# Attention scores and maxima from two diagonal 64x64 tiles instead of block-diagonal copies

**Profile.** How to read it: one execution, slowest core, us unless ns; L and a number is a source line. 1 busy time by engine, 2 the same in 40 slices (tenths; PEclk the granted TensorE clock), 3 DMA queues, 4 the chain that set the end, 5 groups by cost and what they waited for, 6 DMA issues and landing times.

```text
span 212.0 us, 6642 instructions; the slowest of 8 cores (208.3 to 212.0 us)
## 1 busy us (share of the span) xinstructions
PE 186.6 (88%) x2642; PEld 160.7 (76%) x2642; DVE 162.7 (77%) x374; ACT 142.8 (67%) x345; POOL 119.3 (56%) x142
## 2 busy tenths in 40 slices
PE   6479978999999869899969995999699799969993
PEld 6379866788889758688859883888588588858782
DVE  0003898667679988999997699679989997999774
ACT  2013896928999979967974795479759956944230
POOL 8900364713223554576567877684777588454642
PEclk9859999999999999999997999799999999999998
DMA  6999400000002521000057500010010002000002
GB/s 118 252 313 327 173 0 3 3 3 0 3 0 82 220 81 74 0 5 5 2 165 257 203 0 3 0 53 6 0 53 3 0 0 54 3 3 0 5 3 56
DMA packets 4606, 13.40 MB, mean 63 GB/s; under 512 B 984, under 2 KB 1504, under 8 KB 4448
## 3 DMA queue, kind: packets, MB, share of 16 engines
q1 hardware_dynamic: 4144, 12.09, 18.1%
q10 hardware_dynamic: 432, 0.88, 1.9%
HBM read 12.67 MB, written 0.30 MB: 61 GB/s over the span
## 4 chain that ended last, share of the span: by engine, by line
PE 65%; DVE 11%; issue 9%; ACT 7%; DMA 5%; POOL 1%; ACTq 0%; POOLq 0%
PE bank L297 26%; PE bank L431 14%; PE bank L461 5%; DMA xpix<-in_pixels 5%; PE bank L416 4%; PE bank L449 4%; PE bank L369 4%; PE bank L429 4%; PE bank L571 3%; DVE rsum L957 2%; ACT QH L691 2%; DVE KP L932 2%; DVE KH L936 2%; DVE rowmax L944 2%; ACT L738 1%
## 5 line engine op out<-in xcount | busy, mean ns | idle before, releaser
L1238 POOL TENSOR_TENSOR maxdiag<-rowmax,ct 128x288 bf16<-128x288 f32 x72 | 48.3, 673 | 60.6 <-DVE rowmax L944 49.5
L752 ACT ACTIVATE probs<-bank 128x288 f32<-128x288 f32 x72 | 29.3, 407 | 30.5 <-PE bank L431 30.0
L431 PE MATMUL bank<-QH,KP 128*128 128x144 f32 x288 | 47.5, 288 | 0.0
L431 PEld LDWEIGHTS bank<-QH,KP 128*128 128x128 f32 x288 | 40.6, 192 | 0.1
L957 DVE RECIPROCAL rsum<-bank 128x144 f32<-128x144 f32 x36 | 37.7, 1047 | 1.3 <-PE bank L449 1.3
L944 DVE TENSOR_REDUCE rowmax<-bank 128x8 f32<-128x288 f32 x72 | 32.3, 451 | 7.6 <-PE bank L416 5.2
L691 ACT ACTIVATE QH<-qk,ct 128x288 f32<-128x288 f32 x72 | 34.2, 530 | 0.1
L416 PE MATMUL bank<-KH,QP 128*128 128x144 bf16 x144 | 21.0, 230 | 11.1 <-issue 10.5
L936 DVE TENSOR_SCALAR KH<-qk,ct 128x288 bf16<-128x288 f32 x72 | 29.4, 470 | 1.0 <-POOL qk L1193 0.7
L297 PE MATMUL bank<-x_hi,w_hi 128*128 128x288 f32 x84 | 29.0, 346 | 0.5 <-ACT sq L765 0.2
L1230 POOL TENSOR_TENSOR w_lo<-wx,w_hi 128x512 fp32r<-128x512 f32 x21 | 26.8, 1279 | 2.2 <-ACT w_hi L723 2.2
(11 more groups left out here) (124 smaller groups left out, 342.3 us busy)
## 6 DMA issues: line engine op xcount, KB each, us to landing
wx<-in_wqkv SPq DMA_DIRECT2D x8, 768.0 KB, 10.0
wo<-in_wout SPq DMA_DIRECT2D x8, 256.0 KB, 8.4
gate_all<-gate_dram SPq DMA_DIRECT2D x1, 1152.0 KB, 9.1
w<-in_w_attn SPq DMA_DIRECT2D x2, 512.0 KB, 12.1
xpix<-in_pixels ACTq DMA_DIRECT2D x1, 432.0 KB, 10.2
tokw<-in_tok_W SPq DMA_DIRECT2D x1, 384.0 KB, 8.6
ct<-in_table SPq DMA_DIRECT2D x1, 376.0 KB, 10.5
xpix<-in_pixels ACTq DMA_DIRECT2D x1, 288.0 KB, 5.6
```

The costliest lines, as they stand in the source:

```text
L431: last = mm(o[:, g * HT:(g + 1) * HT].rearrange("p (h t) -> p h t", t=T), KP[:, s % 2, g, n], QH[:, s % 2, g, :, image(n)], start=False, s ...
L752: act_f(probs[:, k // 2 % 2, n % 2], scb[k % 2][:, 0:NH * T].rearrange("p (h t) -> p h t", t=T), ACT.Exp, scale=HD ** -0.5)\
L1238: g_.tensor_tensor(maxdiag[:, k % 4], rowmax[:, k % 4].unsqueeze(2).to_broadcast([P, NH, T]), const("negdiag").unsqueeze(1).to_broadcast([ ...
```

**Old kernel.**

- median of 3 runs: 214.82 us (213.8 to 215.04)
- the profiled execution: 213.86 us, span 212.0 us on its slowest core
- spans of the eight cores: 208.3 to 212.0 us
- TensorE matmuls busy: 186.6 us (88%), 2642 instructions
- TensorE weight loads: 160.7 us (76%)
- VectorE: 162.7 us (77%)
- ScalarE: 142.8 us (67%)
- GpSimd: 119.3 us (56%)
- mean granted TensorE clock: 0.963 to 0.993 by core

**Task.**

```python
h = patches @ tok_W.T + tok_b                       # 64 images x 36 tokens x 256
h = h + attention(layernorm(h), rotary=True)        # 16 heads of 16, softmax(q k^T / 4) v, w_out
r = relu(layernorm_128(h' @ rW1.T + rb1))           # h' = layernorm(h)
gates = top2(softmax(r @ rW2.T + rb2))              # zero but for two experts a token
for e in range(8):
    q, k, v = h' @ qW[e].T + qb[e], h' @ kW[e].T + kb[e], h' @ vW[e].T + vb[e]
    o = concat(softmax(q_i k_i^T / 4) v_i for the 16 heads i) @ oW[e].T + ob[e]
    out = out + o * gates[:, e]
h = h + out
```

**Change tried.** The block-diagonal `KP` and `QP` are gone. Each of the two products of an image and a chunk becomes two matmuls, one for each slot, on partitions 0 to 63 and 64 to 127, with outputs on partitions of the same half. The maxima read `QB`, a bf16 cast of the queries padded to 64 columns; the scores read the float32 keys as they are, 36 columns. `qk` is split into `qf` and a `kf` with two buffers. The two or four copies of each half become one cast of the queries, and waits for the copies go.

```diff
         rdiag = sb("rdiag", [RT, NT, RT])
         rope_a = sb("rope_a", [P, UNITS, 2, KC, HALF])
         rope_b = sb("rope_b", [P, UNITS, 2, KC, HALF])
-        qk = sb("qk", [P, 2, KC, TOK])
+        qf = sb("qf", [P, KC, TOK])
+        kf = sb("kf", [P, 2, KC, TOK])
 
         QH = sb("QH", [P, 2, KC, HH, TOK])
-        KP = sb("KP", [P, 2, KC, OWN, P])
         KH = sb("KH", [P, 2, KC, HH, TOK], BF16)
-        QP = sb("QP", [P, 2, KC, OWN, P], BF16)
+        QB = sb("QB", [P, 2, KC, OWN, SLOT], BF16)
         VT = sb("VT", [P, KC, PAIRS, 2 * SLOT])
         VP = sb("VP", [P, 2, OWN, NH, HD, 2])
         rowmax = sb("rowmax", [P, 4, NH])
...
 
         turn_bank = lambda s, u: proj[1] if (s, u) == (1, 0) else proj[u]
 
-        def q_blocks(s, k, j):
+        def q_or_k(s, t):
+
+            return kf[:, s % 2] if t else qf[:]
+
+        def q_cast(s, k):
 
             chunks, tokens, images = part_of(s, k)
-            return QP[slot(j), s % 2, chunks, images, positions(j)], qk[slot(j), 0, chunks, tokens].rearrange("p c (a t) -> p c a t", t=T)
-
-        def k_blocks(s, k, j):
-
-            chunks, tokens, images = part_of(s, k)
-            return KP[slot(j), s % 2, chunks, images, positions(j)], qk[slot(j), 1, chunks, tokens].rearrange("p c (a t) -> p c a t", t=T)
+            return QB[:, s % 2, chunks, images, 0:T], qf[:, chunks, tokens].rearrange("p c (a t) -> p c a t", t=T)
 
         def turned_v(s, u, images):
 
...
                     part = UNITS if s >= 2 or n else 1
                     wait(("q_prep", s * UNITS + part), ("k_prep", s * UNITS + part))
                 if s in (1, 2) and n == 0:
-                    wait(("q_blocks_ready", 2 * s))
+                    wait(("q_cast", s))
                 if k >= 2:
                     wait(("max_ready", k - 1))
                 o = maxb[k % 2]
                 for g in range(KC):
-                    last = mm(o[:, g * HT:(g + 1) * HT].rearrange("p (h t) -> p h t", t=T), QP[:, s % 2, g, n], KH[:, s % 2, g, :, image(n)],
-                              start=True, stop=True)
+                    for j in range(2):
+                        last = mm(o[slot(j), g * HT:(g + 1) * HT].rearrange("p (h t) -> p h t", t=T), QB[slot(j), s % 2, g, n],
+                                  KH[slot(j), s % 2, g, :, image(n)], start=True, stop=True)
                 last.then_inc(S["max_mm"], 1)
 
             def scores(s, n):
...
                 if k >= 2:
                     wait(("exp_done", k - 1))
                 wait(("maxdiag_ready", k + 1))
-                if k == 0:
-                    wait(("k_blocks_ready", 1))
                 o = scb[k % 2]
                 mm(o[:, 0:NH * T], same_slot[:], maxdiag[:, k % 4].rearrange("p h t -> p (h t)"), start=True, stop=False)
                 for g in range(KC):
-                    last = mm(o[:, g * HT:(g + 1) * HT].rearrange("p (h t) -> p h t", t=T), KP[:, s % 2, g, n], QH[:, s % 2, g, :, image(n)],
-                              start=False, stop=(g == KC - 1))
+                    for j in range(2):
+                        last = mm(o[positions(j), g * HT:(g + 1) * HT].rearrange("p (h t) -> p h t", t=T), kf[slot(j), s % 2, g, image(n)],
+                                  QH[slot(j), s % 2, g, :, image(n)], start=False, stop=(g == KC - 1))
                 last.then_inc(S["score_done"], 1)
 
             def values(s, p):
...
                 if t == 0 and s >= 2:
 
                     act.wait_ge(S["q_prep"], s * UNITS)
-                    act.wait_ge(S["q_blocks_ready"], 2 if s == 2 else 4)
-                if t:
-
-                    act.wait_ge(S["k_prep"], n + 1 if s < 2 else (s - 1) * UNITS + UNITS)
+                    act.wait_ge(S["q_cast"], 1 if s == 2 else 2)
                 chunks, tokens, _ = part_of(s, k)
                 width = tokens.stop - tokens.start
                 for i, g in enumerate(range(chunks.start, chunks.stop)):
-                    last = act_f(qk[:, t, g, tokens], proj[t][:, i * width:(i + 1) * width], ACT.Identity,
+                    last = act_f(q_or_k(s, t)[:, g, tokens], proj[t][:, i * width:(i + 1) * width], ACT.Identity,
                                  bias=bias[:, s - 1, t, g:g + 1], scale=1.0)
                 last.then_inc(S[("q_kept", "k_kept")[t]], 1)
 
...
                     act.wait_ge(*((S["rope_ready"], 2 * k + 1) if s == 0 else (S["q_kept"], (s - 1) * UNITS + k + 1)))
                 chunks, tokens, _ = part_of(s, k)
                 for hh in heads:
-                    last = act_f(QH[:, s % 2, chunks, hh, tokens], qk[:, 0, chunks, tokens], ACT.Copy, scale=hmask[:, hh:hh + 1])
+                    last = act_f(QH[:, s % 2, chunks, hh, tokens], qf[:, chunks, tokens], ACT.Copy, scale=hmask[:, hh:hh + 1])
                 return last
 
             def prepare_q(s, k, part):
 
-                mask_q(s, k, (2 * part, 2 * part + 1))
-                last = act_f(*q_blocks(s, k, part), ACT.Copy)
+                last = mask_q(s, k, (2 * part, 2 * part + 1))
                 if part == 1:
-                    last.then_inc(S["q_prep"], 1)
+                    act_f(*q_cast(s, k), ACT.Copy).then_inc(S["q_prep"], 1)
 
             def keep_vt(s, k):
 
...
             prepare_q(0, 0, 0)
             prepare_q(0, 0, 1)
             keep_vt(0, 0)
-
-            act.wait_ge(S["rope_ready"], 2)
-            for j in range(2):
-                last = act_f(*k_blocks(0, 0, j), ACT.Copy)
-            last.then_inc(S["k_blocks_ready"], 1)
             copy_v(0, 0)
             prepare_q(0, 1, 0)
             attend(0, {0: [lambda: prepare_q(0, 1, 1)], 1: [lambda: keep_vt(0, 1)],
...
 
                 dve.wait_ge(*((S["rope_ready"], 2 * k + 2) if s == 0 else (S["k_kept"], (s - 1) * UNITS + k + 1)))
                 chunks, tokens, images = part_of(s, k)
-                src = qk[:, 1, chunks, tokens]
-                if (s, k) != (0, 0):
-                    for j in range(2):
-                        v.tensor_copy(*k_blocks(s, k, j))
+                src = kf[:, s % 2, chunks, tokens]
                 if between:
                     between()
                 for hh in range(HH):
...
         def _(pool):
             g_ = nc.gpsimd
 
-            g_.memset(QP[:].rearrange("p b g a n -> p (b g a n)").bitcast(F32), 0.0)
-            g_.memset(KP[:].rearrange("p b g a n -> p (b g a n)"), 0.0).then_inc(S["tiles_ready"], 1)
+            g_.memset(QB[:].rearrange("p b g a n -> p (b g a n)").bitcast(F32), 0.0).then_inc(S["tiles_ready"], 1)
             g_.memset(VT[:], 0.0).then_inc(S["tiles_ready"], 1)
             g_.memset(VP[:], 0.0).then_inc(S["tiles_ready"], 1)
             pool.wait_ge(S["table_loaded"], 16)
...
             def add_rope(u, t):
                 pool.wait_ge(S["rope_a_made"], 2 * u + t + 1)
                 pool.wait_ge(S["rope_b_made"], 2 * u + t + 1)
-                g_.tensor_tensor(qk[:, t, :, half(u)], rope_a[:, u, t], rope_b[:, u, t], ALU.add).then_inc(S["rope_ready"], 1)
+                g_.tensor_tensor(q_or_k(0, t)[:, :, half(u)], rope_a[:, u, t], rope_b[:, u, t], ALU.add).then_inc(S["rope_ready"], 1)
 
             def router_gates():
 
...
                 g_.tensor_tensor(maxdiag[:, k % 4], rowmax[:, k % 4].unsqueeze(2).to_broadcast([P, NH, T]),
                                  const("negdiag").unsqueeze(1).to_broadcast([P, NH, T]), ALU.mult).then_inc(S["maxdiag_ready"], 1)
 
-            def copy_q_blocks(s, k, done):
+            def cast_q(s, k):
 
                 pool.wait_ge(S["q_kept"], (s - 1) * UNITS + k + 1)
-                for j in range(2):
-
-                    g_.tensor_copy(*q_blocks(s, k, j)).then_inc(S["q_blocks_ready"], 1)
-                    pool.wait_ge(S["q_blocks_ready"], done + j + 1)
+                g_.tensor_copy(*q_cast(s, k)).then_inc(S["q_cast"], 1)
 
             add_rope(0, 0)
             add_rope(0, 1)
...
                 split_w(2, t)
 
             pool.wait_ge(S["w_lo_ready"], 3)
-            copy_q_blocks(1, 0, 0)
+            cast_q(1, 0)
             for s in range(1, STEPS):
                 for n in range(OWN):
                     spread_max(s, n)
                     if s == 1 and n == 4:
-                        copy_q_blocks(2, 1, 2)
+                        cast_q(2, 1)
                     if s == 3 and n == 2:
                         router_gates()
                     if s == 4 and n == 2:
```

More of the change, by code:

```diff
@@ L179, in build @@
             "w_hi_ready w_lo_ready x_hi_ready x_lo_ready wo_hi_ready wo_lo_ready o_hi_ready o_lo_ready "
-            "q_done q_kept q_prep q_blocks_ready k_blocks_ready k_done k_kept k_prep vt_done vt_ready v_done v_free_0 v_free_1 "
+            "q_done q_kept q_prep q_cast k_done k_kept k_prep vt_done vt_ready v_done v_free_0 v_free_1 "
             "max_mm max_ready maxdiag_ready score_done exp_done pv_done rsum_ready o_ready "
```

**After the run.** New time over old: 1.0556, so slower.

The changed kernel took 226.69 us (median of 4 runs, 225.34 to 227.09) against 214.62 us: a ratio of 1.0556, interval 1.0501 to 1.0611, some 12 us slower. The profiled execution's slowest core has a span of 224.4 us; the eight lie between 218.8 and 224.4 us.

What follows compares the result with a forecast made beforehand. The prediction took TensorE to bound the later steps, with VectorE leading the early ones. It summed 214.8 - 16 (copies gone) + 22 (shape changes) = 221 us and predicted 220 us, range 202 to 236.

Steps and rivals of the forecast that it cites:

- The direction: Whole kernel: slower by over 1% at chance 0.52, faster by over 1% at 0.40, within 1% at 0.08.
- the cost of a slot: TensorE's changes of array shape: two entries at 0.1, return for L429 0.1, return for projections 0.2 in half the slots; 0.4 us.
- 55 of 72 slots: Slots estimated to lie on the path, each paying 0.4 us for shape changes on TensorE: 22 us.
- Side-by-side tiles: Two diagonal tiles of each product on TensorE run at the same time, as 128x32 tiles do, so streaming stays equal.
- the other case: Diagonal tiles not side by side: L431 doubles by 0.49 us a slot, time passes 240 us; no separate chance given.
- the gain: Removing the KP and QP copies: about 16 us from late-step waits, early steps and clock.
- nearly all of the 10.5 us: Later steps: TensorE's six waits for the next step's prepared queries and keys, nearly all expected back.
- 4 us in the early steps: Early steps, where VectorE leads: KP copies stand with 2% on the chain, about 4 us to be gained.
- 2 us of clock: Without the long holes on TensorE the clock should fall less often, some 2 us gained.
- the price of a copy: VectorE's KP copies: 34 of 599 ns, 20.4 us in all, taken off by the change.
- 2.4 us of copies a step: Preparation of each next step: two copies per half, about 1.2 us, set against waits of 1.7 to 2.6 us.
- The strongest way to the other side: Changes between 128x128 and 64x64 cost under 0.1 us a slot, loads hidden: 203 us; faster by over 1% had chance 0.40.

**Why the prediction was wrong in size.**

**The main cause of the slowdown is that TensorE changes the shape of its array three or four times more in each slot, and pays 0.10 to 0.20 us each time.** The kernel before made maxima, spread, scores and projections all at 128x128, and only the values of every second slot in 128x32 tiles; the changed one goes from 128x128 to 64x64 for the maxima, back to 128x128 for the spread, to 64x36 for the scores, and back for the projections. With only the matmul form put back to 128x128, and the copies still gone, the kernel took 205.4 us instead of 226.7. With the same matmuls merely reordered so that scores and maxima stand together, it took 215.6 us. With the changed kernel's order and the spread also in 64x64 tiles, it took 209.5 us. The price of each border is the difference in time of the group of matmuls behind it, by the chains of these runs:

| border | with it | without it | cost, us |
|---|---|---|---|
| into 64x64 for the maxima | 0.24 | 0.14 | 0.10 |
| into 128x128 for the spread | 0.23 | 0.12 | 0.11 |
| into 64x36 for the scores | 0.61 | 0.49 | 0.12 |
| into 128x128 for the projections | 0.99 | 0.79 | 0.20 |

Eight slots of the first three and three of the last make 2.64 + 0.60 = 3.24 us a step; the late step's matmul time grew by 3.18 us (16.96 to 20.14).

The Trainium skill, TensorEngine Tiling (Array Packing), "Key Properties", says that changing the tiling mode, and not just the tile, drains TensorE. The trace agrees: 0.40 us a slot here, while 64x64 followed by 64x36 cost nothing.

**The direction was forecast rightly, and so was the cost of a slot; the total came out near by luck.** The prediction read 0.20 us from projections behind 128x32 tiles, estimated 0.1 us for each smaller border, and made 0.4 us a slot; measured were 0.40. It took 55 of 72 slots to lie on the path, 22 us in all. The changed kernel is 21.3 us behind the one with whole products (226.7 - 205.4), but this is not 55 slots: matmuls on the chain that ended last grew by about 25 us (79% of 204.1 us to 83% of 224.4 us), some 5 us of that covered waits that the kernel with whole products still had, and a wait for the gates that no term of the sum held added 2.5 us on the slowest core.

**Side-by-side tiles.** The prediction took the two diagonal tiles to run at the same time, and held 240 us ready for the other case. They do: eight 64x36 records take 0.49 us, as four at 128x128 did, once no border stands in front. The same page, "Gotcha 1: PSUM Pressure", says that different row tiles cannot access one PSUM bank simultaneously. Here the two row tiles wrote the two halves of one bank's partitions at full rate, so for that case the measurement decides against the sentence.

**The step that failed is the gain.** The prediction gave the missing copies 16 us: nearly all of the 10.5 us that TensorE waited in front of the next step's maxima, 4 us in the early steps and 2 us of clock. In the kernel with whole products, where the gain stands alone, it was 9 us (214.4 to 205.4): 5.1 us of the wait came back and 5.4 us were left. The other 4 us are as much as was forecast for the early steps, though no run took these alone, and none shows the 2 us of clock. With 16 us for the 9 the forecast came to 220 us, a slowdown of 5 us where 12 were measured.

The term was mis-sized in the price of a copy. The prediction took the mean of 599 ns, but a copy that meets nothing takes 0.29 us (least, median and longest in ns):

```profile
L932 DVE COPY KP<-qk x34: 292/612/1378, 30.2 to 185.3; 64x288 f32<-64x288 f32 x34
```

Thirty-four at 0.29 us are 10 us, not 20.4. In the late steps the longer copy of each pair, 0.69 us (at 185.28 us), runs beside GpSimd's spread of 0.67 us (at 185.13 us). Such time did not go away with the copies: the key masks behind them took it over. These take 0.36 us alone, but 1.53 us where one meets GpSimd's subtraction of 1.48 us, and their total rose from 29.4 to 40.6 us. This is the end of a late step in the kernel before:

```profile
184.97 1.00 DVE L932 COPY KP<-qk 64x288 f32<-64x288 f32 x2
185.76 1.49 POOL L1224 TENSOR_TENSOR o_lo<-OT,o_hi 128x576 fp32r<-128x576 f32 x1
185.98 2.27 DVE L936 TENSOR_SCALAR KH<-qk,ct 128x288 bf16<-128x288 f32 x4
188.35 0.29 PE L416 MATMUL bank<-KH,QP 128*128 128x144 bf16 x2 [1.70 <-issue]
```

And the same four masks in the kernel with whole products and no copies:

```profile
177.62 2.78 DVE L923 TENSOR_SCALAR KH<-kf,ct 128x288 bf16<-128x288 f32 x4
```

The last mask ends 0.10 us before the maxima begin, in the kernel before and without the copies alike, so the wait is for VectorE's masks and not for ScalarE's queries. The prediction set 2.4 us of copies a step against this wait of 1.70 us, but two copies of together 1.00 us stood there. Without them the masks took 0.51 us longer, and 0.53 us of the wait stayed. The prediction also called these waits 1.7 to 2.6 us long; the shortest of the six is 1.06 us.

That the masks are long because of GpSimd was shown by shortening its two long subtractions and nothing else: the masks fell to 27.9 us, the wait to 0.6 us, and the kernel from 205.4 to 200.0 us. Not all of these 5.4 us need be gain that had been taken back: a mask met the same subtraction in the kernel before too (1.43 us at 185.98 us), and no run shortened the subtractions there. The Trainium skill, GPSIMD Engine Reference, "1. Specifications", lists GpSimd's SBUF interfaces as shared with VectorE, with contention for VectorE instructions in a 2-port mode or with two SBUF inputs; the 1.53 us above agree with such sharing, and no run shows in which mode the masks ran.

**A second flaw lies in adding gain and loss as if they were independent.** With tiles and with all copies kept the kernel took 227.2 us, only 0.5 us more than without the copies (2.0 us in the mean over the cores), and had 2.0 us of that wait left instead of 10.5. TensorE's slots had become 0.4 us longer, so the preparation was nearly ready in time anyway. The waits did vanish in the changed kernel, but it was mostly the slower matmuls that covered them. So the split depends on the order in which it is taken: first the copies away (9 us gained) and then the tiles (21 us lost), or first the tiles (12.7 us lost) and then the copies away (0.5 us gained). Both ways end at the same 12 us.

**A term that was missing** is the wait for the router's gates. In the changed kernel TensorE stood still for it for 1.8 to 2.5 us on four cores, and these ended at 222.9 to 224.4 us; the others waited 0.9 us or less and ended at 218.8 to 220.6 us. The kernel before has no such wait on its slowest core. So some of the 12 us, which are read on the slowest core, are this wait and not the matmuls; no run took it away alone.

**The strongest way to the other side**, borders below 0.1 us a slot and 203 us, did not happen: they cost four times that.

**What to carry to other kernels.**

Count TensorE's changes of array shape along the program order, not only its matmuls: if a part goes into 64-row tiles, put its neighbours in the same shape or next to each other. Price a wait that a faster helper should remove from the run in which TensorE's time is as it will be afterwards; a slower TensorE hides the same wait for nothing. And when work leaves VectorE, price it by what an instruction takes alone, and look at what GpSimd does in that stretch, since the next VectorE instruction may inherit the stall.

**What the runs showed that was not expected.**

- A VectorE mask of 128x288, bf16 from float32, lasts 0.36 us alone and up to 1.53 us beside a GpSimd subtraction of 1.48 us. Cutting ten of GpSimd's long subtractions, 1.4 us each, took 5.4 us off a kernel bound by TensorE.
- One wait was worth more than its length: on the slowest core of the changed kernel TensorE stood still for 2.51 us at 118.12 us, until the gates had landed; that step took 24.33 us, 4.2 us more than the next, and the granted clock of the stretch from 108 to 128 us was 0.91. Cores 3 and 7 lacked the wait, had a granted clock of 1.00 in that stretch and ended at 219.2 and 218.8 us instead of 224.4; a part of that distance, 0.6 us for core 3 and 2.5 us for core 7, stands in shorter waits for the first loads.
